# Local attention: dividing by the softmax's sums after the weighted sum of values instead of before

## The diff under test

The exponentials are transposed as they are, not yet divided. The weighted sum swaps its operands: the transposed probabilities are now the loaded weights and the values move, so the result has tokens on partitions. VectorE inverts the sums once for each half (128x8) and multiplies the 128x512 result in PSUM by them into a new tile `o`; TensorE transposes `o` back, four 128x128 blocks for each half, into the bank it came from, and ScalarE copies that as before. The orders of TensorE and VectorE are changed around it; those of ScalarE and GpSimd are not.

```diff
     def transpose_prob(pe, l, s, a):
-        pe.wait_ge(prob_ready, STEPS * unit(l, s) + a + 1)
+        pe.wait_ge(exp_ready, STEPS * unit(l, s) + a + 1)
...
     def weighted(pe, l, s, half):
...
-        for c in range(HALF):
-            for cols, values in ((slice(0, P), v[:, s, 0]), (slice(P, P + WINDOW), v_mid[:, s]),
-                                 (slice(P + WINDOW, 2 * P), v[:, s, 1])):
-                for e in range(2):
-                    head = 2 * (HALF * half + c) + e
-                    last = nc.tensor.matmul(
-                        o_bank(half)[HEAD_DIM * e:HEAD_DIM * (e + 1), c * SEQ_LEN + cols.start:c * SEQ_LEN + cols.stop],
-                        values[:, HEAD_DIM * head:HEAD_DIM * (head + 1)],
-                        prob_T[:, 2 * half + e, 2 * c * P + cols.start:2 * c * P + cols.stop], start=True, stop=True)
+        for e in range(2):
+            for c in range(HALF):
+                head = 2 * (HALF * half + c) + e
+                at = (e * HALF + c) * T * HEAD_DIM
+                for rows, j, values in ((slice(0, P), 0, v[:, s, 0]), (slice(0, WINDOW), 1, v_mid[:, s]),
+                                        (slice(WINDOW, P), 1, v[:, s, 1])):
+                    last = nc.tensor.matmul(o_bank(half)[rows, at + j * HEAD_DIM:at + (j + 1) * HEAD_DIM],
+                                            prob_T[:, 2 * half + e, (2 * c + j) * P + rows.start:(2 * c + j) * P + rows.stop],
+                                            values[:, HEAD_DIM * head:HEAD_DIM * (head + 1)],
+                                            start=True, stop=True, skip_group_check=True)
+        last.then_inc(o_in_psum, 1)
+
+    def transpose_out(pe, l, s, half):
+        pe.wait_ge(o_ready, 2 * unit(l, s) + half + 1)
+        for g in range(2 * HALF):
+            last = nc.tensor.transpose(o_bank(half)[:, g * P:(g + 1) * P], o[:, half, g * P:(g + 1) * P], k.ident[:])
         last.then_inc(oT_in_psum, 1)
...
-    def divide(dve, l, s, a):
-        i = STEPS * unit(l, s) + a
-        dve.wait_ge(exp_ready, i + 1)
-        nc.vector.reciprocal(inv_total[:, a, :], total[:, a, :]).then_inc(inv_total_ready, 1)
-        dve.wait_ge(inv_total_ready, i + 1)
-        nc.vector.tensor_tensor(by_row(prob[:, a]), by_row(prob[:, a]),
-                                inv_total[:, a, :].unsqueeze(2).broadcast_to([P, STEPS, P]),
-                                ALU.mult).then_inc(prob_ready, 1)
+    def invert_totals(dve, l, s, half):
+        dve.wait_ge(exp_ready, STEPS * unit(l, s) + 2 * half + 2)
+        nc.vector.reciprocal(inv_total[:, 2 * half:2 * half + 2, :], total[:, 2 * half:2 * half + 2, :])\
+          .then_inc(inv_total_ready, 1)
+
+    def divide(dve, l, s, half):
+        n = 2 * unit(l, s) + half + 1
+        dve.wait_ge(o_in_psum, n)
+        dve.wait_ge(inv_total_ready, n)
+        nc.vector.tensor_tensor(o[:, half].rearrange("p (g e d) -> p e g d", e=2, d=HEAD_DIM),
+                                o_bank(half).rearrange("p (e g d) -> p e g d", e=2, d=HEAD_DIM),
+                                inv_total[:, 2 * half:2 * half + 2, :].unsqueeze(3).broadcast_to([P, 2, STEPS, HEAD_DIM]),
+                                ALU.mult).then_inc(o_ready, 1)
...
   TensorE, first sequence
                         transpose_prob(pe, l, 0, 3)
+                        transpose_out(pe, l, 0, 0)
                         transpose_qk(pe, l, 1, 0, KEYS)
                         weighted(pe, l, 0, 1)
+                        transpose_out(pe, l, 0, 1)
+                        transpose_qk(pe, l, 1, 0, QUERIES)
                         transpose_qk(pe, l, 1, 1, KEYS)
-                        transpose_qk(pe, l, 1, 0, QUERIES)
                         attention_out(pe, l, 0)
   TensorE, second sequence
                         weighted(pe, l, 1, 0)
+                        weighted(pe, l, 1, 1)
+                        transpose_out(pe, l, 1, 0)
                         if not more and follow:
                             follow.pe(pe, 3)
                         if more:
                             transpose_rows(pe, l + 1, 0)
-                        weighted(pe, l, 1, 1)
+                        transpose_out(pe, l, 1, 1)
   VectorE, first sequence
                         rotate(dve, l, 1, 0, KEYS)
-                        divide(dve, l, 0, 0)
                         row_tops(dve, l, 0, 2)
-                        divide(dve, l, 0, 1)
                         row_tops(dve, l, 0, 3)
                         head_squares(dve, l, 1, 0, KEYS)
-                        divide(dve, l, 0, 2)
                         rotate(dve, l, 1, 0, QUERIES)
+                        invert_totals(dve, l, 0, 0)
                         unit_norm(dve, l, 1, 0, KEYS)
                         rotate(dve, l, 1, 1, KEYS)
                         head_squares(dve, l, 1, 0, QUERIES)
+                        divide(dve, l, 0, 0)
+                        invert_totals(dve, l, 0, 1)
                         head_squares(dve, l, 1, 1, QUERIES)
                         head_squares(dve, l, 1, 1, KEYS)
-                        divide(dve, l, 0, 3)
                         rotate(dve, l, 1, 1, QUERIES)
+                        divide(dve, l, 0, 1)
                         unit_norm(dve, l, 1, 0, QUERIES)
                         unit_norm(dve, l, 1, 1, KEYS)
   VectorE, second sequence
                         row_tops(dve, l, 1, 2)
-                        divide(dve, l, 1, 0)
                         row_tops(dve, l, 1, 3)
                         ffn_affine(dve, l, 0)
-                        divide(dve, l, 1, 1)
-                        divide(dve, l, 1, 2)
-                        divide(dve, l, 1, 3)
+                        invert_totals(dve, l, 1, 0)
                         hidden(dve, l, 0, 0)
                         hidden(dve, l, 0, 1)
                         hidden(dve, l, 0, 2)
+                        divide(dve, l, 1, 0)
+                        invert_totals(dve, l, 1, 1)
                         add_ffn(dve, l, 0)
+                        divide(dve, l, 1, 1)
```

More of the change, by code:

```diff
@@ L1349, in local_attention @@
     exp_ready, inv_total_ready = sem("exp_ready"), sem("inv_total_ready")
-    prob_ready, prob_T_in_psum, prob_T_ready = sem("prob_ready"), sem("prob_T_in_psum"), sem("prob_T_ready")
+    prob_T_in_psum, prob_T_ready, o_in_psum, o_ready = sem("prob_T_in_psum"), sem("prob_T_ready"), sem("o_in_psum"), sem("o_ready")
     oT_in_psum, oT_ready, attn_in_psum = sem("oT_in_psum"), sem("oT_ready"), sem("attn_in_psum")
@@ L1781, in run @@
     def run(follow):
-        nonlocal neg_top, total, inv_total, prob, prob_T, oT, f_stats, f_mv, f_var, f_rstd, fh, fhT, gelu, hid
+        nonlocal neg_top, total, inv_total, prob, prob_T, o, oT, f_stats, f_mv, f_var, f_rstd, fh, fhT, gelu, hid
         with ExitStack() as work:
@@ L1794, in run @@
             oT = sb("oT", [P, HP, SEQ_LEN])
+            o = sb("o", [P, 2, 512])
             f_stats = sb("f_stats", [P, SEQS, T, 2 * 6])
@@ L2077, in _ @@
                             add_sin(pool, l + 1, 0, 1, QUERIES)
-    neg_top = total = inv_total = prob = prob_T = oT = f_stats = f_mv = f_var = f_rstd = fh = fhT = gelu = hid = None
+    neg_top = total = inv_total = prob = prob_T = o = oT = f_stats = f_mv = f_var = f_rstd = fh = fhT = gelu = hid = None
     return Steps(run, begin_pe, begin_dve, begin_act, begin_pool)
```

## The program it belongs to

```python
def local_attention(q, k, v):
    ...
    sim = jnp.einsum('bhwid,bhwjd->bhwij', bq, bk)
    ...
    sim = jnp.where(mask, -jnp.finfo(sim.dtype).max, sim)
    attn = jax.nn.softmax(sim, axis=-1)
    out = jnp.einsum('bhwij,bhwjd->bhwid', attn, bv)
    return out.reshape(b, h, n, d)

def _layer(x, wqkv, qs, ksc, wo, lg, lb, w1, b1, w2, b2):
    ...
    o = local_attention(q, k, v)
    o = o.transpose(0, 2, 1, 3).reshape(b, n, INNER)
    x = x + o @ wo
    h = shift_token(x)
    ...                      # layer norm
    h = h @ w1 + b1
    a, g = jnp.split(h, 2, axis=-1)
    h = a * jax.nn.gelu(g, approximate=False)
    x = x + h @ w2 + b2
    return x
```

## Baseline

| | before |
|---|---|
| time, median of 3 (lowest to highest) | 520.02 us (517.93 to 523.25) |
| the profiled execution's own time | 518.87 us |
| its span on the slowest core (all cores) | 517.1 us (508.5 to 517.1) |
| TensorE matmul, busy | 395.7 us (77%), 2772 instructions |
| TensorE weight load, busy | 297.4 us (58%) |
| VectorE, busy | 343.8 us (66%), 837 instructions |
| ScalarE, busy | 252.1 us (49%), 725 instructions |
| GpSimd, busy | 188.8 us (37%), 164 instructions |
| mean granted TensorE clock, eight cores | 0.936 to 0.953 of full speed |

### Profiler output for the unedited kernel

How to read it: one execution, slowest core, us unless ns; L and a number is a source line. 1 busy time by engine, 2 the same in 40 slices (tenths; PEclk the granted TensorE clock), 3 DMA queues, 4 the chain that set the end, 5 groups by cost and what they waited for, 6 DMA issues and landing times. The chain is left out here.

```text
span 517.1 us, 7982 instructions; the slowest of 8 cores (508.5 to 517.1 us)
## 1 busy us (share of the span) xinstructions
PE 395.7 (77%) x2772; PEld 297.4 (58%) x2772; DVE 343.8 (66%) x837; ACT 252.1 (49%) x725; POOL 188.8 (37%) x164
## 2 busy tenths in 40 slices
PE   5887788788889788787868286858668888777795
PEld 5576666675565566545656265635336466554585
DVE  2466667644566765776745489799984865859643
ACT  1304444413244764475735646654632838358461
POOL 1013442310372813627101154356693540916301
PEclk9999999989995999999889778797989999999989
DMA  8920000000000000000000000000000000000000
GB/s 236 340 75 2 0 2 0 2 1 1 0 2 0 2 1 1 0 2 1 3 0 0 3 1 0 1 0 0 3 0 2 0 1 2 1 1 1 1 1 20
DMA packets 1047, 9.15 MB, mean 18 GB/s; under 512 B 112, under 2 KB 112, under 8 KB 752
## 3 DMA queue, kind: packets, MB, share of 16 engines
q1 hardware_dynamic: 1008, 8.65, 5.2%
HBM read 8.39 MB, written 0.26 MB: 17 GB/s over the span
## 5 line engine op out<-in xcount | busy, mean ns | idle before, releaser
L1683 POOL TENSOR_TENSOR loc_qk_sb<-loc_qk_sb,loc_by_sin_sb 128x512 f32<-128x512 f32 x32 | 44.8, 1402 | 72.7 <-DVE loc_by_sin_sb L1538 72.7
L186 PE MATMUL psum<-pack_first_sb 128*128 128x128 f32 x416 | 58.2, 297 | 9.0 <-DMA pack_first_sb<-pack_first 5.7
L186 PEld LDWEIGHTS psum<-pack_first_sb 128*128 128x128 f32 x416 | 56.2, 213 | 11.9 <-DMA pack_first_sb<-pack_first 5.7
L1193 POOL TENSOR_TENSOR ssm_read_sb<-ssm_state_sb,ssm_c_row_sb 128x512 f32<-128x512 f32 x32 | 42.4, 1324 | 54.7 <-ACT ssm_c_row_sb L1172 25.8
L1689 POOL TENSOR_TENSOR loc_inv_norm_sb<-loc_ss_sb,neg_half_sb 128x8 f32<-128x8 f32 x32 | 56.0, 1756 | 14.0 <-DVE loc_ss_sb L1547 13.4
L1658 ACT ACTIVATE loc_prob_sb<-psum,loc_neg_top_sb 128x128 f32<-128x128 f32 x128 | 45.1, 382 | 20.3 <-DVE loc_neg_top_sb L1566 20.1
L982 PE MATMUL psum<-ssm_read_sb,pack_first_sb 128*128 128x256 f32 x128 | 39.8, 443 | 4.7 <-DVE ssm_gated_sb L1064 2.5
L1556 DVE SCALAR_TENSOR_TENSOR loc_qk_sb<-loc_inv_norm_sb,loc_qk_sb 128x512 f32<-128x512 f32 x32 | 31.7, 1000 | 12.7 <-POOL loc_inv_norm_sb L1689 11.4
L1396 PE MATMUL psum<-pack_loc_sb,loc_hT_sb 128*128 128x512 f32 x64 | 35.5, 667 | 3.5 <-ACT loc_hT_sb L1631 3.5
L1448 PEld LDWEIGHTS psum<-loc_kT_sb,loc_qT_sb 64*64 64x64 f32 (+1 forms) x512 | 25.8, 173 | 11.2 <-issue 7.6
L1448 PE MATMUL psum<-loc_kT_sb,loc_qT_sb 64*64 64x64 f32 (+2 forms) x512 | 31.7, 281 | 0.0
(11 more groups left out here) (208 smaller groups left out, 926.6 us busy)
## 6 DMA issues: line engine op xcount, KB each, us to landing
pack_loc_sb<-pack_loc SPq DMA_DIRECT2D x1, 4232.0 KB, 26.4
pack_lin_sb<-pack_lin SPq DMA_DIRECT2D x1, 1926.0 KB, 13.0
pack_moe_sb<-pack_moe SPq DMA_DIRECT2D x1, 768.0 KB, 8.0
pack_ssm_sb<-pack_ssm SPq DMA_DIRECT2D x1, 679.0 KB, 27.6
pack_first_sb<-pack_first SPq DMA_DIRECT2D x1, 332.0 KB, 4.5
x_sb<-x SPq DMA_DIRECT2D x1, 256.0 KB, 3.0
out<-x_sb SPq DMA_DIRECT2D x1, 256.0 KB, 2.0
```

The source lines that it names most:

```text
L186: k.nc.tensor.matmul(out[:, 0:P], k.ident[:], k.ident[:], start=True, stop=True)
L1193: nc.gpsimd.tensor_tensor(read[:, s], state[:, s], c_row[:, s:s + 1, :].broadcast_to([P, C, W]), ALU.mult).then_inc(read_ready, 1)
L1683: nc.gpsimd.tensor_tensor(qk[:, j, half], qk[:, j, half], by_sin[:, j, half], ALU.add)\
```

## A guess before measuring

No engine alone was taken to bound local attention, but a chain of waits passing between engines. Losses of 1.6 us (first sequence) and 5.2 us (second) made 6.8 us, with 526.0 us forecast, between 518.5 and 532.0.

## On the chip

Slower: a run takes 7.3% more time than it did.

| | before | after |
|---|---|---|
| time, median of 4 (lowest to highest) | 519.95 us (517.93 to 523.25) | 560.1 us (556.32 to 563.47) |
| ratio to before, 95% interval | | 1.0732 (1.064 to 1.0823) |
| span of the profiled execution, slowest core | 517.1 us | 558.9 us |
| TensorE matmul, busy | 395.7 us | 446.2 us |
| VectorE, busy | 343.8 us | 324.1 us |

The kernel is slower by 7%, about six times the loss that was forecast. In this execution six of the eight cores also spent 58 to 135 us at a granted clock of 0.81: cores 0 to 3 in stretches between 140 and 380 us, cores 4 and 5 from 475 us on, in the second block's last layer. Cores 6 and 7 had none of it and took 554.0 and 548.2 us. In the profiled executions of the kernel before, and of the three experiments in which the weighted sum's shapes are grouped or all alike, no core shows it.

What follows compares the result with a forecast made beforehand.

Steps and rivals of the forecast that it cites:

- The step that failed: Local attention on TensorE: the weighted sum of a half was still taken at 1.05 us after the change.
- All other terms: Local attention's waits: 1.6 us lost in the first sequence and 5.2 us in the second, together 6.8 us.
- The largest single claim: Second sequence: division delays the residual addition about 1.9 us, next transposes and output product about 1.5 us; twice, 3.0 us.
- the relief of VectorE: VectorE 14.6 us less busy; little of it arrives in the first sequence, faster probabilities win nothing in the second.
- The way named for the other side: VectorE's freed 14.6 us lie on the chain in half the units, additions hide: 513 us; over 1% faster given 0.13.

## Review

### Why the prediction was wrong

**The main cause is the shape of the weighted sum's products on TensorE.** The step that failed: the prediction kept the weighted sum at its old 1.05 us for half of a unit, and gave no reason, although the change swaps what is loaded and what moves. Swapping the operands made one product of every head a full 128x128 tile that moves only 64 columns, between pairs of 128x64 half tiles. At the whole clock the 24 instructions then took 2.51 us: 1.46 us more, 16 times, 23 us. The forecast of 526.0 us, with a range up to 532.0, left this term out; 560.1 us were measured, against 520.0 before.

**That it is the shape, and not the swap, was shown on the chip.** With the same products ordered by shape the half took 1.64 us and the kernel 540.8 us; with every full tile split into two half tiles it took 1.10 us and the kernel 523.9 us, against 518.3 us of the kernel before there. So a half loses 0.87 us to six of its seven changes of shape (0.145 us each). The other 0.54 us are the one change that is left in the ordered run and, by difference about 0.4 us, the width of the full tiles, whose instructions follow each other after 0.11 us although they move only 64 columns, where a pair of half tiles needs 0.06 us.

**A second part of the loss is TensorE's clock, and it hangs on the first.** The prediction said nothing of the clock. In the changed kernel, on its slowest core, the granted clock was 1.00 in the first weighted sum of the second block's first layer, then TensorE stood idle for 1.78 us, and in the second slow weighted sum it fell to half (1.2 GHz): a mean of 0.61 there and 0.67 in what follows, so that four transposes took 1.11 us instead of 0.66. With short weighted sums, all of half tiles, the clock was 1.00 in every weighted sum of every core, with the same idle time. With the idle time filled by dummy products it was 1.00 in that place too, but it still fell in some of the slow weighted sums of the second sequence, which have no idle time in front of them. So the slow products bring the fall, and the idle time helps it on; when it comes in the single case is not shown. On six of the other seven cores the clock stayed at 1.00 in the same place, so the 3.65 us are not the rule.

**Its size is a difference of cores, not a measurement by itself.** The eight cores with half tiles took 516.4 us in the mean, four cores with slow products and dummies 539.2 us, two cores of the changed kernel without any stretch at 0.81 551.1 us: about 23 us for the products, as above, and about 12 us for the falls to half that the dummies took away, less what the dummies cost themselves. A third part is not in these cores: six others of the changed kernel stood at a granted clock of 0.81 for 58 to 135 us, and the slowest took 558.9 us. Four cores of the run with dummies showed it too, no core of the kernel before or with the products ordered by shape or all of half tiles; why it comes was not tested. By the medians, which are of slowest cores, 560.1 less 523.9 us is 36 us, of which 23 us are the products' own and 13 us are left for the clock at both lowered levels.

**The rest of the sum came out right in total.** All other terms were forecast at 6.8 us (which on the 520.02 us before would make 526.8 us, not 526.0); with the weighted sum all of half tiles the kernel is slower by 1.2% (0.7 to 1.7%), about 6 us. The largest single claim was that in the second sequence the output product would start 1.5 us later, since a division now stands on VectorE in front of the residual addition. From the start of the down projection, in the chain before

```profile
433.76 1.60 PE psum L1511 x12
```

to the output product it was 5.14 us before (433.76 to 438.90) and is 6.69 us with half tiles (436.11 to 442.80): 1.55 us. The size was right, but the path was another. The addition did come later, 1.84 us behind the start of the weighted sum where it had come 0.04 us behind it. But it was not what held the transposes up, as the timeline with half tiles shows:

```profile
438.85 0.69 DVE L1589 TENSOR_TENSOR loc_o_sb<-psum,loc_inv_total_sb 128x512 f32<-128x512 f32 x1 [2.01 <-PE psum L1472]
439.56 0.37 DVE L1638 TENSOR_TENSOR y_sb<-psum,y_sb 128x256 f32<-128x256 f32 x1
439.66 0.66 PE L1482 MATMUL psum<-pack_first_sb,loc_o_sb 128*128 128x128 f32 x4
440.16 0.38 PE L1391 MATMUL psum<-pack_first_sb,y_sb 128*128 128x128 f32 x2
```

The addition (the second row) was done at 439.93, while TensorE worked without a pause through both weighted sums and the four transposes of the divided result (third row), which the new order puts ahead of the next layer's transposes (fourth row). Those could not have started before 440.16 with an earlier addition either.

**But its two sides were both too small.** The prediction held that the relief of VectorE would win almost nothing, and put the loss at 6.8 us. With half tiles, and with the division and its transposes left out altogether, the kernel took 509.7 us, 8.6 us less than before, so the passes that are gone and the new orders together win more than was said (how much each, no run shows); and the division with its transposes costs 14.2 us. The errors nearly cancelled, which is luck and not a confirmation of each term.

**The way named for the other side, 513 us, did not come.** It asked that VectorE's relief lie on the chain in half of the units and that the division and the transposes hide behind other work. The first half may have held (8.6 us won). The second did not: without division and transposes the kernel takes 509.7 us, with them, and short weighted sums, 523.9 us.

### What to carry to other kernels

When the operands of a product are swapped, cost it anew by the tile that it loads: the shape of the loaded tile, its width against the moving columns, and the shape of its neighbours, not the number of products. Products of one shape belong together (1.64 us instead of 2.51 for the same 24 instructions); where a full tile with few moving columns stands among half tiles, splitting it into a pair of half tiles can be faster although it adds instructions (32 instead of 24 here, 1.10 us). An optimization that moves work from one engine behind another should be tested once with the new work left out: that shows what it can win at most (8.6 us here) and what the new work costs (14.2 us). A forecast that comes true in its size should still be followed along the chain: here the 1.5 us came by TensorE's order and not by the addition that was blamed.

### What the runs showed of the hardware that was not expected

A change between 128x128 and 128x64 tiles cost 0.145 us in the mean at the whole clock, more than an instruction of a full tile itself (0.11 us). A 128x128 tile took as long to use with 64 moving columns as with 128 (0.11 us), while a pair of 128x64 tiles took 0.06 us with 64 and 0.11 us with 128. And the granted clock fell to half while TensorE was at work without a pause: within weighted sums of mixed shapes, after 1.78 us of idle time (5 of 8 on the two cores without a stretch at 0.81) and also with none in front (4 of 8), but in none of the 64 stretches of half tiles alone, half of which had the same idle time in front.
